# Attention b: sums over keys and transposed tiles share three PSUM banks in turn, large tiles are asked for two rounds later, and the last head pair runs in another order with two tiles by DRAM instead of four

## The chip, the core and the metric

One core of a Trainium2 chip runs the whole program. TensorE (PE) multiplies and writes PSUM, VectorE (DVE), ScalarE (ACT) and GpSimd (POOL) work elementwise, and SyncE (SP) issues most transfers. Each engine runs its own instructions in order and waits on semaphores. The metric is the device time of the program in microseconds, median of the runs.

## The reference, cut

Four layers run over 1024 tokens of width 256: attention a, a feed-forward layer, attention b, the same feed-forward layer again. The change lies in the middle of attention b (16 heads, causal). There the kernel works with the keys in a compressed form, so that the weighted sum over keys is taken over 64 numbers per token.

```python
q = jnp.concatenate([q_c, q_r], axis=-1)
k = jnp.concatenate([k_c, k_r], axis=-1)
scores = jnp.einsum('bhqd,bhkd->bhqk', q, k) * scale
scores = jnp.where(causal[None, None], -jnp.inf, scores)
probs = jax.nn.softmax(scores.astype(jnp.float32), axis=-1).astype(q.dtype)
attn = jnp.einsum('bhqk,bhkd->bhqd', probs, v)
```

## The kernel before

`attend_b` works through 8 head pairs g. Each has 8 query tiles qt of 128 queries, of which tile qt sees qt+1 tiles of keys. A pair's tile is a *unit*, written (g,qt); its two heads are two *steps*, so there are 64 units and 128 steps, 16 steps a pair. The order of the tiles in a pair is the table `FIRST`, `MIDDLE` or `LAST` of the class `OrderB`. "Tiles" of scores, transposes or sums below means blocks of 128 keys of one head (of sums: of a unit, for both heads).

The work of a step: PE makes the scores (L2164 to L2166, and the causal mask, L2168) in a ring of four PSUM banks, one bank for up to four tiles and two for more; DVE takes the row maximum (L2210); ACT the exponential (L2243) into `prob_b`. The probabilities must then be transposed, so that keys lie on partitions. Units with qt < 4 ("short") are transposed by PE (L2176) into bank 4 or 5, two steps later, and copied by ACT into `pT_b` (L2236). Units with qt >= 4 ("long") go by DRAM: DVE transposes blocks of 32x32 (L2219), SP writes them to `blocks_away` (L2269) and reads them back rearranged into one of two buffers, `pT_long` and `w_vo`, in four transfers (L2278). A read waits until the sum that last used the buffer is done. `w_vo`'s own content is kept in DRAM (`w_away`) and comes back before the last pair (L2261). The sum over keys of a unit (L2194) is then made by PE into bank 6, always this one, and copied by DVE into `oT_b` (L2204).

The order is written out in rounds. In round i each engine does, in this order: PE the extras of the pair (products for the next pair's queries, L1739 to L1741; reciprocals, L1866 and L1881), the scores of step i, the transposes of step i-2, and the sums that `pv_at` lists for round i; DVE the copy of the sums of round i-1, extras, the maximum of step i, the block transpose of step i-1, and in two rounds of a pair the split of the next pair's queries (L1833); ACT the copy of the transposes of step i-2, the copy of the query product (L1747), the exponential of step i. A short unit is summed four rounds after its second step. A long unit waits for a model of time in `OrderB.__init__`, which lets `AWAY` = 13 us pass after its second step and gives it a round without a short sum. In the pairs 2 to 5 this puts (g,4) into round 10 of its own pair, (g,5) into round 14, (g,6) into round 2 of the next pair and (g,7) into round 6.

The lines around the sum are

```python
for u in od.pv_at.get(i, ()):
    if od.pv_of[u] > 1:
        pe.wait_ge(s("o_out"), od.pv_of[u] - 1)
```

so each sum waits until DVE has copied the sum before it.

Of the kernel before, what the change touches and what calls it, by code (L numbers as in the profile page):

```python
# [33 lines left out]
P = 128  # L34
S = 1024
# [2005 lines left out]
class OrderB:  # L2041
# [4 lines left out]
    LONG = 4  # L2046
    FIRST = (0, 1, 2, 3, 4, 5, 6, 7)
    MIDDLE = (0, 4, 1, 5, 2, 6, 3, 7)
    LAST = (7, 6, 0, 5, 1, 4, 2, 3)
    SLOTS = 3  # L2050
    AWAY = 13.0

    def __init__(self):
        pairs = NH // 2
        self.units = [(g, qt) for g in range(pairs)
                      for qt in (self.FIRST if g == 0 else self.LAST if g == pairs - 1 else self.MIDDLE)]
        self.steps = [(u, j) for u in range(len(self.units)) for j in range(2)]
        self.qt_of = [self.units[u][1] for u, _ in self.steps]
        self.NS = len(self.steps)
        self.is_long = [qt >= self.LONG for qt in self.qt_of]  # L2060
        self.n_ch = [1 if q < 4 else 2 for q in self.qt_of]
        self.first_ch = [sum(self.n_ch[:i]) for i in range(self.NS + 1)]
        self.short_before = [sum(not x for x in self.is_long[:i]) for i in range(self.NS + 1)]
        self.long_before = [sum(self.is_long[:i]) for i in range(self.NS + 1)]
        self.long_units = [u for u, (_, qt) in enumerate(self.units) if qt >= self.LONG]
        self.short_units = [u for u, (_, qt) in enumerate(self.units) if qt < self.LONG]


        now, end = 0.0, []
        ready = {}  # L2070
        self.pv_at = {}
        late = list(self.long_units)
        i = 0
        while len(sum(self.pv_at.values(), [])) < len(self.units):
            if i < self.NS:
                now += 0.2 + 0.23 * (self.qt_of[i] + 1)
                end.append(now)
                u, j = self.steps[i]
                if j == 1:
                    ready[u] = now + self.AWAY  # L2080
            if 2 <= i < self.NS + 2 and not self.is_long[i - 2]:
# [4 lines left out]
            for u in here:  # L2086
                now += 0.25 * (self.units[u][1] + 1)
            if here:
                self.pv_at[i] = here
# [4 lines left out]
        self.pv_order = sum((self.pv_at[r] for r in sorted(self.pv_at)), [])  # L2094
        self.pv_of = {u: n + 1 for n, u in enumerate(self.pv_order)}
        self.pairs_out = [max(self.pv_of[u] for u, (h, _) in enumerate(self.units) if h <= g) for g in range(pairs)]

    def short_sum(self, i):
# [396 lines left out]
```

## Time and profile before

| | us |
|---|---|
| median of 3 runs | 764.58 (764.13 to 764.66) |
| the profiled execution | 764.61 |
| its span | 762.8 |
| attention b's loop | 320 to 669.92 |
| PE busy in the span | 632.6 (83%) |
| DVE busy | 505.6 (66%) |
| ACT busy | 397.7 (52%) |

The span is what the profile covers; the rest lies around it. A gap on an engine is worth something only if the work after it could have started earlier, so each gap is followed to the next wait behind it. Times of rows are counted from the start of the span.

### The profile page before, as it was taken

The page shows a single profiled execution, that of the slowest core. Times are in us where ns is not written, and L with a number is a line of the kernel's source. Part 1 is how long each engine was busy: PE and PEld are TensorE (multiplying, and loading weights), DVE is VectorE, ACT ScalarE, POOL GpSimd, SP SyncE. Part 2 cuts the span into 40 slices and gives each one's busy share as a digit, 9 for nine tenths or more (in the row PEclk, how much of TensorE's full clock was granted, in tenths as well). Part 3 has the DMA queues.
Part 4 walks back from the last instruction along what each step waited for, and adds up shares of the span by engine and source line. Part 5 has one row for each costly group of instructions (what it writes and reads, how often), then busy time and mean ns, then how long its engine had stood idle before and what let it go on. Part 6 is the DMA issues. An engine that isn't in the chain of part 4 may idle for free. (4 is left out here: it accounts for less than half of the span.)

```text
span 762.8 us, 12692 instructions
## 1 busy us (share of the span) xinstructions
PE 632.6 (83%) x4588; PEld 446.5 (59%) x4588; DVE 505.6 (66%) x924; ACT 397.7 (52%) x833; POOL 182.9 (24%) x157
## 2 busy tenths in 40 slices
PE   3999889998678789796698989898888867778886
PEld 2655434333467647574566666666666555567775
DVE  5665878893876864767466666767575763447866
ACT  1556757786279532354345545545454532533784
POOL 4001211121133000172233415251614302223300
PEclk9998989999899999799899989999999985988998
DMA  3000120000290010227866757676767767700001
GB/s 124 1 2 2 39 76 2 3 3 0 60 348 2 7 66 15 84 90 193 206 168 177 194 144 190 184 181 171 196 174 183 192 196 188 197 12 1 1 1 55
DMA packets 64633, 78.73 MB, mean 103 GB/s; under 512 B 5820, under 2 KB 57276, under 8 KB 63932
## 3 DMA queue, kind: packets, MB, share of 16 engines
q1 hardware_dynamic: 62812, 73.41, 35.3%
q10 hardware_dynamic: 1760, 4.52, 2.2%
q8 instruction: 37, 0.61, 0.3%
q14 instruction: 24, 0.20, 0.1%
HBM read 42.92 MB, written 30.41 MB: 96 GB/s over the span
## 5 line engine op out<-in xcount | busy, mean ns | idle before, releaser
L2243 ACT ACTIVATE prob_b<-banks,nmax 128x128 f32<-128x128 f32 (+7 forms) x128 | 94.7, 740 | 92.2 <-DVE nmax L2210 90.9
L2210 DVE TENSOR_REDUCE nmax<-banks 128x1 f32<-128x128 f32 (+7 forms) x128 | 94.7, 741 | 60.4 <-PE banks L2168 60.1
L591 DVE TENSOR_REDUCE nmp<-banks 128x2 f32<-128x1024 f32 (+3 forms) x96 | 87.8, 953 | 21.1 <-PE banks L480 16.9
L2164 PE MATMUL banks<-k_hl,q_hl 128*128 128x512 f32 (+2 forms) x192 | 77.9, 406 | 14.5 <-ACT prob_b L2243 8.4
L687 ACT ACTIVATE pT_a<-banks 128x512 f32<-128x512 f32 (+3 forms) x136 | 58.4, 482 | 29.2 <-PE banks L504 28.3
L2165 PE MATMUL banks<-k_hl,q_hl 128*128 128x512 f32 (+2 forms) x192 | 69.3, 361 | 0.0
L2166 PE MATMUL banks<-k_hl,q_hl 128*128 128x512 f32 (+2 forms) x192 | 69.2, 360 | 0.0
L2236 ACT ACTIVATE pT_b<-banks 128x128 f32<-128x128 f32 (+3 forms) x64 | 27.8, 435 | 79.2 <-PE banks L2176 75.2
L1768 POOL TENSOR_TENSOR qs<-xn,cos 128x512 f32<-128x512 f32 x28 | 35.7, 1276 | 103.2 <-ACT xn L1747 102.9
L2194 PE MATMUL banks<-w_vo,c_tok 128*64 128x128 f32 x440 | 34.3, 318 | 31.3 <-DVE oT_b L2204 17.5
L385 POOL TENSOR_SCALAR_AFFINE_SELECT pT_a<-pT_a 128x512 f32<-128x512 f32 x32 | 22.5, 707 | 151.2 <-ACT pT_a L687 128.4
L2164 PEld LDWEIGHTS banks<-k_hl,q_hl 128*128 128x128 f32 x192 | 38.0, 198 | 32.1 <-issue 12.7
L2194 PEld LDWEIGHTS banks<-w_vo,c_tok 128*64 128x64 f32 x440 | 29.9, 162 | 34.7 <-DVE oT_b L2204 22.7
L1810 POOL TENSOR_TENSOR qs<-qs 64x1024 f32<-64x1024 f32 x14 | 33.3, 2375 | 67.9 <-issue 66.3
L504 PE MATMUL banks<-qT,kT 64*128 64x512 f32 (+3 forms) x192 | 41.5, 438 | 8.2 <-ACT pT_a L687 3.4
L2204 DVE COPY oT_b<-banks 128x128 f32<-128x128 f32 x64 | 18.0, 281 | 41.6 <-PE banks L2194 41.5
L2219 DVE STREAM_TRANSPOSE x<-prob_b 128x640 f32<-128x640 f32 (+3 forms) x43 | 44.4, 1032 | 1.7 <-DMA blocks_away<-x 1.7
L518 PE MATMUL banks<-pT_a,v_a 128*32 128x512 f32 (+3 forms) x384 | 42.0, 518 | 0.7 <-ACT pT_a L687 0.4
L504 PEld LDWEIGHTS banks<-qT,kT 64*128 64x128 f32 x192 | 19.2, 192 | 39.2 <-ACT pT_a L687 16.4
L2166 PEld LDWEIGHTS banks<-k_hl,q_hl 128*128 128x128 f32 x192 | 38.3, 200 | 4.7
L473 PE MATMUL banks<-kT,qT 64*128 64x512 f32 (+3 forms) x192 | 38.9, 418 | 2.6 <-DVE nmp L591 1.6
L2165 PEld LDWEIGHTS banks<-k_hl,q_hl 128*128 128x128 f32 x192 | 38.4, 200 | 4.6
(311 smaller groups left out, 1415.6 us busy)
## 6 DMA issues: line engine op xcount, KB each, us to landing
w_vo<-blocks_away SPq DMA_DIRECT2D x28, 256.0 KB, 5.2
pT_long<-blocks_away SPq DMA_DIRECT2D x28, 224.0 KB, 4.5
blocks_away<-x SPq DMA_DIRECT2D x11, 512.0 KB, 3.3
w_vo<-blocks_away SPq DMA_DIRECT2D x28, 192.0 KB, 4.9
pT_long<-blocks_away SPq DMA_DIRECT2D x28, 160.0 KB, 3.6
blocks_away<-x SPq DMA_DIRECT2D x10, 448.0 KB, 4.3
blocks_away<-x SPq DMA_DIRECT2D x11, 384.0 KB, 2.7
qs<-xn ACTq DMA_DIRECT2D x28, 128.0 KB, 4.3
```

What stands on the lines that cost most here:

```text
L473: ins = pe.matmul(out[:, j, 0:n], k.qT[r, 2 * g + p, qt * P:(qt + 1) * P], k.kT[r, 2 * g + p, c * BANK:c * BANK + n], start=True, stop=not ...
L504: pe.matmul(exp_bank(i, j)[:, 0:BANK - q0], k.kT[r, 2 * g + p, kt * P:(kt + 1) * P], k.qT[r, 2 * g + p, half * BANK + q0:(half + 1) * BANK ...
L518: ins = pe.matmul(summed()[32 * j:32 * j + 32, q0:BANK], k.v_a[:, kt, 4 * g + j, :], k.pT[:, i % w.SLOTS, j, 0:BANK - q0], start=(kt == 0) ...
L591: dve.tensor_reduce(k.nmp[:, u % 2, ch, qt % 4, 2 * p:2 * p + 2], max_banks(i)[:, :, 0:n], AX.X, ALU.max, negate=True).then_inc(s("max"), 1)
L687: act.activation(out[:, j, :], exp_bank(i, j)[:, 0:BANK - q0], ACT.Exp).then_inc(s("exp"), 1)
L2164: pe.matmul(bank, hi, k.k_hi[:, c0:c0 + n], start=True, stop=False)
L2165: pe.matmul(bank, hi, k.k_lo[:, c0:c0 + n], start=False, stop=False)
L2166: ins = pe.matmul(bank, lo, k.k_hi[:, c0:c0 + n], start=False, stop=not last)
L2194: ins = pe.matmul(k.ps[KVL * jj:KVL * (jj + 1), 6, 0:P], k.c_tok[:, b, :], p, start=(b == 0), stop=(b == qt))
L2210: dve.tensor_reduce(k.nmax[:, qt_of[i], h:h + 1], scores_of(i), AX.X, ALU.max, negate=True).then_inc(s("max"), 1)
L2219: dve.transpose(staged(m).rearrange("p i (b r) -> p b i r", r=32), probs_of(m, 0, (qt_of[m] + 1) * P).rearrange("p (b i r) -> p b i r", i= ...
L2243: act.activation(probs_of(i, 0, (qt_of[i] + 1) * P), scores_of(i), ACT.Exp, bias=k.nmax[:, qt_of[i], h:h + 1], accum_out=k.den[:, qt_of[i] ...
```

## The change

Four things change, all in `OrderB` and `attend_b`.

1. Banks 4, 5 and 6 are one ring (`RING`). Transposed tiles (one use per bank of up to four tiles) and sums take them in turn, in PE's order. Each use waits for the copy out of the bank's last use, three uses before: ACT's (`out`) if that was a transpose, DVE's (`o_out`) if it was a sum.
2. `LAG` = 16 us takes the place of `AWAY` = 13, and at most one unit is summed in a round. In the pairs 1 to 5 (g,6) is summed in round 4 of the next pair instead of 2, (g,7) in round 8 instead of 6; (6,6) goes from round 114 to 115, (6,7) from 116 to 119; (g,4) and (g,5) stay, but for (1,4), which goes from 24 to 26. (0,4), (0,5), (0,6), (0,7) move from rounds 15, 18, 20, 22 to 18, 20, 22, 23.
3. The last pair's order is 0,7,1,6,2,5,4,3 instead of 7,6,0,5,1,4,2,3, and only its tiles 7 and 6 go by DRAM. Tiles 5 and 4 are transposed by PE, two uses of the ring for each step, and copied by ACT into the buffer that they would have been read into.
4. (7,7) is summed in round 122 instead of 118, (7,6) in 126 instead of 122. The loop has 133 rounds instead of 134.

The core of the diff:

```diff
-    LAST = (7, 6, 0, 5, 1, 4, 2, 3)
+    LAST = (0, 7, 1, 6, 2, 5, 4, 3)
+    AWAY, AWAY_LAST = (4, 5, 6, 7), (7, 6)
-    AWAY = 13.0
+    LAG = 16.0
+    RING = (4, 5, 6)
...
-            here = [self.steps[i - 4][0]] if self.short_sum(i) else []
-            if late and late[0] in ready and not here and (ready[late[0]] <= now or i >= self.NS + 4):
-                here.append(late.pop(0))
+            if 4 <= i < self.NS + 4 and not self.is_away[i - 4] and self.steps[i - 4][1] == 1:
+                due.append(self.steps[i - 4][0])
+            u = None
+            for v in due:
+                if v in self.small or not any(x < v for x in late):
+                    u = v
+                    break
+            if u is not None:
+                due.remove(u)
+            elif late and late[0] in ready and (ready[late[0]] <= now or i >= self.NS + 4 or
+                                                any(v in self.large and v > late[0] for v in due)):
+                if not any(v in self.large and v < late[0] for v in due):
+                    u = late.pop(0)
...
+        uses = []
+        for r in range(self.rounds):
+            if 2 <= r < self.NS + 2 and not self.is_away[r - 2]:
+                uses += [("turn", self.turned_before[r - 2] + c) for c in range(self.n_ch[r - 2])]
+            if r in self.pv_at:
+                uses.append(("sum", self.pv_at[r]))
+        self.bank = {x: self.RING[n % 3] for n, x in enumerate(uses)}
+        self.before = {x: uses[n - 3] for n, x in enumerate(uses) if n >= 3}
...
+    def ring_free(pe, use):
+
+        what, n = od.before.get(use, ("none", 0))
+        if what == "turn":
+            pe.wait_ge(s("out"), n + 1)
+        elif what == "sum":
+            pe.wait_ge(s("o_out"), od.pv_of[n])
...
-                    if n >= 2:
-                        pe.wait_ge(s("out"), n - 1)
-                    for b in range(qt_of[i - 2] + 1):
-                        ins = pe.transpose(k.ps[:, 4 + n % 2, b * P:(b + 1) * P], probs_of(i - 2, b * P, (b + 1) * P), k.ident[:, :])
+                    for c in range(od.n_ch[i - 2]):
+                        n = od.turned_before[i - 2] + c
+                        ring_free(pe, ("turn", n))
+                        for b in range(4 * c, min(4 * c + 4, qt_of[i - 2] + 1)):
+                            ins = pe.transpose(k.ps[:, od.bank["turn", n], (b % 4) * P:(b % 4 + 1) * P],
+                                               probs_of(i - 2, b * P, (b + 1) * P), k.ident[:, :])
...
-                    if od.pv_of[u] > 1:
-                        pe.wait_ge(s("o_out"), od.pv_of[u] - 1)
+                    ring_free(pe, ("sum", u))
...
+                    for c in range(od.n_ch[i - 2]):
+                        n = od.turned_before[i - 2] + c
+                        act.wait_ge(s("turned"), n + 1)
+                        if before is not None:
+                            act.wait_ge(s("pv"), od.pv_of[before])
+                        tiles = min(4, qt_of[i - 2] + 1 - 4 * c)
...
+                        act.activation(turned_probs(u, j, 4 * c, tiles), k.ps[:, od.bank["turn", n], 0:tiles * P], ACT.Copy)\
...
-                if not is_long[i]:
+                if not is_away[i]:
```

What this makes of PE's order. The handover from pair 5 to pair 6, rounds 98 to 101, before (`pT_long,c_tok` x14 is the sum of (5,6), `ident,prob_b` a transpose):

```order
L2176 MATMUL banks<-ident,prob_b 128x128
L2194 MATMUL banks<-pT_long,c_tok 64x128 x14
L1739 MATMUL banks<-cp0,aw0 128x512
...
L2168 MATMUL banks<-mask_bf,ident_bf 128x128
L2176 MATMUL banks<-ident,prob_b 128x128
L2164 MATMUL banks<-k_hl,q_hl 128x256
...
L2168 MATMUL banks<-mask_bf,ident_bf 128x128
L1739 MATMUL banks<-cp0,aw0 128x512
```

and in the changed kernel, where L2203 to L2207 are the lines of the scores, L2215 that of the transposes and L2231 that of the sums:

```order
L2215 MATMUL banks<-ident,prob_b 128x128
L1739 MATMUL banks<-cp0,aw0 128x512
...
L2207 MATMUL banks<-mask_bf,ident_bf 128x128
L2215 MATMUL banks<-ident,prob_b 128x128
L2203 MATMUL banks<-k_hl,q_hl 128x256
...
L2207 MATMUL banks<-mask_bf,ident_bf 128x128
L2231 MATMUL banks<-pT_long,c_tok 64x128 x14
L1739 MATMUL banks<-cp0,aw0 128x512
```

The sum of (5,6) stood ahead of the query product and of the scores of steps 99 and 100, and stands behind them now. Rounds 102 to 104 differ in the same way for (5,7).

The end of the loop on PE, before: scores of steps 126 and 127, three tiles or four to a transpose, sums of (7,5), then of (7,2) and (7,3), and (7,4) last:

```order
L2168 MATMUL banks<-mask_bf,ident_bf 128x128
L2176 MATMUL banks<-ident,prob_b 128x128 x3
L2164 MATMUL banks<-k_hl,q_hl 128x512
...
L2168 MATMUL banks<-mask_bf,ident_bf 128x128
L2176 MATMUL banks<-ident,prob_b 128x128 x3
L2194 MATMUL banks<-pT_long,c_tok 64x128 x12
L2176 MATMUL banks<-ident,prob_b 128x128 x8
L2194 MATMUL banks<-pT_b,c_tok 64x128 x14
L2194 MATMUL banks<-w_vo,c_tok 64x128 x10
```

and in the changed kernel, from round 125 on:

```order
L2207 MATMUL banks<-mask_bf,ident_bf 128x128
L2215 MATMUL banks<-ident,prob_b 128x128 x6
L2231 MATMUL banks<-pT_b,c_tok 64x128 x6
...
L2207 MATMUL banks<-mask_bf,ident_bf 128x128
L2215 MATMUL banks<-ident,prob_b 128x128 x5
L2231 MATMUL banks<-w_vo,c_tok 64x128 x14
...
L2207 MATMUL banks<-mask_bf,ident_bf 128x128
L2215 MATMUL banks<-ident,prob_b 128x128 x5
L2231 MATMUL banks<-pT_long,c_tok 64x128 x12
L2215 MATMUL banks<-ident,prob_b 128x128 x8
L2231 MATMUL banks<-w_vo,c_tok 64x128 x10
L2231 MATMUL banks<-pT_b,c_tok 64x128 x8
```

The transposes of steps 123, 124 and 125 are new; the last sums are (7,6), (7,5), (7,4) and (7,3). On SP, the tail of the loop before, from the read of (7,7) on:

```order
L2278 DMA pT_long<-blocks_away 32x4x512 x4
L2269 DMA blocks_away<-x 128x4x224
L2269 DMA blocks_away<-staged 128x4x224
L2278 DMA w_vo<-blocks_away 32x4x448 x4
L2269 DMA blocks_away<-x 128x4x192 x2
L2278 DMA pT_long<-blocks_away 32x4x384 x4
L2269 DMA blocks_away<-staged 128x4x160
L2269 DMA blocks_away<-x 128x4x160
L2278 DMA w_vo<-blocks_away 32x4x320 x4
L2282 DMA x<-x_away 128x2048
```

and now:

```order
L2323 DMA pT_long<-blocks_away 32x4x512 x4
L2313 DMA blocks_away<-x 128x4x224
L2313 DMA blocks_away<-staged 128x4x224
L2323 DMA w_vo<-blocks_away 32x4x448 x4
L2327 DMA x<-x_away 128x2048
```

The writes and reads of (7,5) and (7,4) are gone, and `x` comes back right behind the read of (7,6).

## Rows read from the trace of the kernel before

**Rows 1.** Busy time by stretch: start:end, length, engines with (instructions), granted clock, DMA share, GB/s
```profile
400.00:600.00 200.00, 174.55 (x1365) 129.88 (x1366) 134.19 (x207) 102.94 (x231) 74.22 (x50) 0.97 0.70 180
...
600.00:669.92 69.92, 50.30 (x399) 39.47 (x398) 35.82 (x56) 27.75 (x60) 11.24 (x5) 0.80 0.71 191
...
640.18:669.92 29.74, 24.18 (x210) 19.18 (x210) 11.91 (x23) 10.94 (x28) 6.29 (x3) 0.84 0.68 177
...
650.52:661.55 11.03, 10.16 (x100) 7.99 (x99) 6.41 (x12) 7.98 (x21) 3.98 (x2) 1.00 0.66 169
```

**Rows 2.** Waits of 400 to 600: engine, line, releaser: us in total, times, longest
```profile
PE banks L2194 <- DVE oT_b L2204: 14.8, 8, 3.4
...
PE banks L2194 <- DMA w_vo<-blocks_away: 4.0, 5, 1.3
...
PE banks L2176 <- ACT prob_b L2243: 2.3, 5, 0.5
...
PE banks L1739 <- ACT xn L1747: 2.1, 5, 0.4
```

**Rows 3.** Timeline, end of pair 5: start, us, engine, line, operation [idle before <- releaser]
```profile
561.60 2.68 DVE L1833 TENSOR_TENSOR q_hl<-qs,q_hl 128x1024 fp32r<-128x1024 f32 x1 [0.78 <-ACT q_hl L1825]
...
565.40 0.28 DVE L2204 COPY oT_b<-banks 128x128 f32<-128x128 f32 x1
...
565.51 0.69 ACT L2243 ACTIVATE prob_b<-banks,nmax 128x512 f32<-128x512 f32 x1 [3.94 <-DVE nmax L2210]
...
565.73 1.53 PE L2194 MATMUL banks<-w_vo,c_tok 128*64 128x128 f32 x24 [3.33 <-DVE oT_b L2204]
...
567.19 0.50 PE L2164 MATMUL banks<-k_hl,q_hl 128*128 128x512 f32 x1
...
568.70 0.23 PE L2168 MATMUL banks<-mask_bf,ident_bf 128*128 128x128 bf16 x1
...
571.62 1.11 ACT L2243 ACTIVATE prob_b<-banks,nmax 128x1024 f32<-128x1024 f32 x1 [1.61 <-DVE nmax L2210]
...
572.88 0.50 PE L2164 MATMUL banks<-k_hl,q_hl 128*128 128x512 f32 x1 [0.39 <-ACT prob_b L2243]
```

**Rows 4.** Timeline, end of pair 2, where the clock fell
```profile
442.24 2.83 PE L2194 MATMUL banks<-w_vo,c_tok 128*64 128x128 f32 x24 [3.30 <-DVE oT_b L2204]
...
449.36 1.11 ACT L2243 ACTIVATE prob_b<-banks,nmax 128x1024 f32<-128x1024 f32 x1 [0.21 <-DVE nmax L2210]
...
451.55 0.50 PE L2164 MATMUL banks<-k_hl,q_hl 128*128 128x512 f32 x1
```

**Rows 5.** Timeline of PE, handover from pair 5 to pair 6
```profile
579.90 1.12 PE L1739 MATMUL banks<-cp,aw 128*128 128x512 f32 x2 [0.42 <-ACT xn L1747]
...
584.07 0.44 PE L2176 MATMUL banks<-ident,prob_b 128*128 128x128 f32 x2 [0.46 <-ACT prob_b L2243]
...
585.47 1.97 PE L2194 MATMUL banks<-w_vo,c_tok 128*64 128x128 f32 x32 [0.96 <-DMA w_vo<-blocks_away]
```

**Rows 6.** Timeline of PE, handover from pair 0 to pair 1
```profile
379.61 3.63 PE L2194 MATMUL banks<-w_vo,c_tok 128*64 128x128 f32 x32 [3.07 <-DMA w_vo<-blocks_away]
...
383.17 1.12 PE L1739 MATMUL banks<-cp,aw 128*128 128x512 f32 x2
...
385.72 0.39 PE L2176 MATMUL banks<-ident,prob_b 128*128 128x128 f32 x2
```

**Rows 7.** Timeline of PE, last pair and the start of the stage behind
```profile
640.18 3.68 PE L2194 MATMUL banks<-pT_long,c_tok 128*64 128x128 f32 x32 [3.34 <-DMA pT_long<-blocks_away]
...
660.53 1.09 PE L2176 MATMUL banks<-ident,prob_b 128*128 128x128 f32 x8
...
666.91 2.40 PE L2194 MATMUL banks<-w_vo,c_tok 128*64 128x128 f32 x20 [2.99 <-DMA w_vo<-blocks_away]
...
669.95 4.19 PE L1069 MATMUL banks<-q_hl,aw 128*128 128x256 f32 x21 [0.65 <-PEq L2145]
...
678.84 2.73 PE L1069 MATMUL banks<-q_hl,k_hl 128*128 128x256 f32 x21
```

More of the change, by code:

```diff
@@ L2066, in __init__ @@
[L2066 to L2072, printed above, removed]
+        self.turned_before = [sum(n for n, x in zip(self.n_ch[:i], self.is_away) if not x) for i in range(self.NS + 1)]
+        self.away_before = [sum(self.is_away[:i]) for i in range(self.NS + 1)]
+        self.small = [u for u, (_, qt) in enumerate(self.units) if qt < 4]
+        self.large = [u for u, (_, qt) in enumerate(self.units) if qt >= 4]
@@ L2073, in __init__, with place, plan @@
+        self.plan()
+    def place(self, u):
+        units = self.small if u in self.small else self.large
+        n = units.index(u)
+        return n % 2, units[n - 2] if n >= 2 else None
+    def plan(self):
+        now, ready, late, due, self.pv_at, done = 0.0, {}, list(self.away_units), [], {}, 0
         i = 0
-        while len(sum(self.pv_at.values(), [])) < len(self.units):
+        while done < len(self.units):
             if i < self.NS:
                 now += 0.2 + 0.23 * (self.qt_of[i] + 1)
-                end.append(now)
@@ L2087, in __init__ @@
+            if u is not None:
+                self.pv_at[i] = u
                 now += 0.25 * (self.units[u][1] + 1)
-            if here:
-                self.pv_at[i] = here
+                done += 1
             if i < self.NS and i % 16 in (1, 3, 5, 7):
@@ L2093, in __init__ @@
         self.rounds = i + 1
[L2094 to L2098, printed above, removed]
-        return 4 <= i < self.NS + 4 and not self.is_long[i - 4] and self.steps[i - 4][1] == 1
+        order = [self.pv_at[r] for r in sorted(self.pv_at)]
+        self.pv_of = {u: n + 1 for n, u in enumerate(order)}
+        self.pairs_out = [max(self.pv_of[u] for u, (h, _) in enumerate(self.units) if h <= g) for g in range(NH // 2)]
+        uses = []
[6 more added lines that the diff above has]
+        self.before = {x: uses[n - 3] for n, x in enumerate(uses) if n >= 3}
 def attend_b(nc, k, queries):
     s, od = queries.s, queries.order
-    units, steps, qt_of, first_ch, NS, is_long = od.units, od.steps, od.qt_of, od.first_ch, od.NS, od.is_long
+    units, steps, qt_of, first_ch, NS, is_away = od.units, od.steps, od.qt_of, od.first_ch, od.NS, od.is_away
     SLOTS = od.SLOTS
-    slots_per_short = 2
-    long_at = {u: n for n, u in enumerate(od.long_units)}
-    short_at = {u: n for n, u in enumerate(od.short_units)}
+    away_at = {u: n for n, u in enumerate(od.away_units)}
     def scores_of(i):
```

85 lines of the change are left out of this document (42 added, 43 removed).

## The prediction

> **What bounds the kernel now.** I read the stretches first [rows 1]. Attention b's loop runs from 320 us to 669.92; that stretch is all that the change touches. In 400 to 600 TensorE (PE) is busy for 174.55 of 200 us, VectorE (DVE) for 134.19, ScalarE (ACT) for 102.94: PE leads, but 25 us of it are idle. From 600 on it is worse: 50.30 busy of 69.92, at a granted clock of 0.80. So the question is which idle time goes. The waits of 400 to 600 [rows 2] put 14.8 us on "sum over keys waits for the copy of the sum before it" (`L2194 <- DVE oT_b`), 4.0 on a sum that waits for its tile from DRAM, 2.3 on transposes and 2.1 on query products that wait for ACT.
>
> The largest must be followed further. One pair's end is spelled out in [rows 3]: PE finished the transposes of round 94 at 562.4 and could have summed unit (5,5), but bank 6 was full. DVE stood in a 2.68 us subtraction (561.60), then in a product and a row maximum, and copied bank 6 out only at 565.40. PE started at 565.73, after 3.33 us idle. But what comes after that sum? The scores of step 95 need the exponential of step 93, which ACT started at 565.51 and which takes 0.69: they could not start before 566.2, and did at 567.19. And the scores of step 98 (572.88) waited again, 0.39 us, for the exponential of step 95, which began at 571.62 because DVE came to its maximum that late, after the subtraction for the next head. None of these DVE and ACT times hangs on the sum. So the 3.33 us lie beside a DVE chain that ends later: without the bank wait PE reaches step 98 about 0.9 us sooner and waits 1.3 instead of 0.4.
>
> **The change part by part.**
>
> *C, the ring of three banks.* There are five such waits in 400 to 600, one a pair, 1.80 to 3.35 us and 14.0 together, and a sixth of 3.47 behind them; their sum would be 17.5 us. By the argument above they are worth nothing in the pairs that meet the 0.39 wait at the end. In two pairs the clock fell in the gap (24 matmuls took 2.83 us instead of 1.53 at 442.24), and there PE came late: the scores started at 451.55 where their exponential was done at 450.47 (449.36 + 1.11) [rows 4]; the other such pair gives as much. C is 0 to 2.2 us; I take 1.0. New waits of the ring: a transpose may now wait for a DVE copy. The tightest is step 93's transpose, which takes the bank of the sum of round 93, copied by 565.68, while PE gets there at about 568.0: 2.3 us to spare.
>
> The Trainium skill (Perfetto Trace Analysis, section Optimizing Tensor Performance, Matmuls) wants independent matmul groups to rotate through different PSUM banks, so that the evacuation of one overlaps the matmuls of the next. By that rule the 17.5 us would go whole; it is the second rival below. The rows show the bank wait, and behind it another that the ring doesn't touch.
>
> *B, the sums of the large tiles asked for two rounds later.* In pair after pair (g,6) goes from round 2 of the next pair to round 4, and (g,7) from round 6 to 8. The PE work is the same, but it now stands behind scores that feed DVE and ACT. At one handover [rows 5]: 0.42 before a product that waits for ACT's copy of the product before it (ACT had stood behind a transpose that PE made only after the sum), 0.46 before a transpose that waits for its exponential, 0.96 for the tile from DRAM. With (5,6) behind the scores of two more steps, each of the first two gets a sum of seven tiles as cover (1.7 us, as eight take 1.97), and (5,7), which landed at 585.4, is asked for two rounds or some 5 us later. What is next there is PE's own work, with no wait until the next pair's end. Over the five handovers of 400 to 600 the rows give 4.0 + 2.3 + 2.1 and the 0.8 that is left of 14.8 after the five long ones: 9.2. The floor is the DRAM wait alone, 4.0. I take 7.5. The SP queue is not held up: the read of (6,5) waits for the end of sum (5,7), which now ends near 588.7 on this trace's scale, as early as the write before that read has landed; a read that comes a little late falls into the pair's end, where PE waits anyway.
>
> *A, the first handover.* (0,6) and (0,7) waited for DRAM, (0,7) for 3.07 us, and it ran at the lower clock: 3.63 us [rows 6] where eight tiles take 1.97 [rows 5]. (0,4), (0,5), (0,6) and (0,7) go from rounds 15, 18, 20, 22 to 18, 20, 22, 23. x_away and w_away are under way there, so I leave the landing of (0,7) at 379.6: what PE can put before it is the work of round 23, which ran from 383.17 to 386.1 after it, 3.0 us. The bound above adds the lost clock (1.7 us in the last sum), the one below is 0, if landings move with the sums that free the buffers. I take 2.5.
>
> *D, the last pair.* Units (7,5) and (7,4) are now turned by PE. Removed: 4 block transposes of DVE, 4 writes, 8 reads and the wait of 2.99 us at the very end for (7,4) [rows 7]. Added: 22 transposes on PE, at 1.09 us for 8 [rows 7] 3.0 us, and 8 copies on ACT, each bounded by the exponential over a bank, 0.69 [rows 3]: at most 5.5 us, beside PE. The order is 0,7,1,6,2,5,4,3 instead of 7,6,0,5,1,4,2,3. The DRAM queue isn't shorter where it matters: the read of (6,7), the return of all of w_vo and the two writes of (7,7) are still one pile on the queue before (7,7)'s read, which landed at 640.18 after 3.34 us of waiting [rows 7]. DVE reaches these writes no sooner (two smaller units come before). So I hold 640.2 as an anchor: sum (7,7) starts then, before in round 118, now in round 122. After it 24 tiles of scores are left instead of 34, 33 transposes instead of 19, 33 tiles of sums instead of 36. With 1.74 us for 8 tiles of scores (567.19 to 568.93 [rows 3]), 1.09 for 8 transposes [rows 7] and 1.97 for 8 tiles of a sum [rows 5] that is -2.2, +1.9 and -0.7. Idle time: PE was busy for 24.18 of the 29.74 us to 669.92 [rows 1], 5.6 idle; I keep 2.5 for the tail (copies of (7,4) wait for sum (7,6), then an exponential, a transpose, a copy, a sum): -3.1. Sum (7,4) took 2.40 at the lower clock [rows 7] where five tiles at 1.97 for eight take 1.2: -1.2. Together -5.3; the two spreads of the reciprocals, which now lie before the anchor, round it to 6.0. Bounds: 3 (all idle stays, the rest of the sum) and 10 (the anchor comes 3.5 us earlier).
>
> The Trainium skill (TensorE: Matmul & The Clock Gate, section PE-mode transpose) says that the full clock doesn't engage for transposes. In 650.52 to 661.55 the granted clock was 1.00 [rows 1], and 8 transposes in it took 1.09 us [rows 7], so the trace disagrees for transposes among matmuls. By that rule the new last rounds would run at 1.2 GHz; that is the third rival.
>
> *E, the stage behind.* Its first 21 matmuls took 4.19 us [rows 7] after the idle end; the like 21 at 678.84 took 2.73, 1.5 less. With PE busy to the end I take 1.0 (0 to 1.5). The rest of the program, 93 us, moves as it is.
>
> **Sum.** 1.0 + 7.5 + 2.5 + 6.0 + 1.0 = 18.0 us off the profiled execution's 764.61 (span 762.8, 1.8 around it; the median of the runs is 764.58): 746.6.
>
> **The rivals.** (1) *DMA takes the place.* DMA's share is 0.70 already [rows 1]; if each handover waits for tiles as long as before, only D and E and a little of A stay: about 9 us, 755.6. For: DRAM waits stand at every handover. Against: the waits for tiles are 4.0 us in five handovers, 1.3 at most, and the tiles are asked for some 5 us later. (2) *The ring is worth its full waits*, 17.5 instead of 1: 730. Against it stand the rows of [rows 3]. (3) *The last pair gives nothing*: its transposes run at the lower clock (33 transposes and 33 sum tiles at half speed add about 6 us), 753. (4) *Slower: the ring gives DVE's lateness to the transposes.* Before, no transpose waited for DVE. If DVE copies the sum of round 93 more than 2.3 us later than now, step 93's transpose waits, behind it the scores of step 96 and the next pair's products, and the pile of DVE work (561.60 to 571.6) moves into the dense part. Priced at the 3.3 us that it replaces, for six handovers 20 us, and with B gone too: 764.6 + 20 - 10 = 775. It decides from 2.3 us of delay on; half of that price gives about 765. (5) *It does nothing*: the sums only trade places, 764.
>
> **Chances.** Forecast 0.63 (range of its own 740 to 752); rival 1 0.15; rival 2 0.05; rival 3 0.06; rival 4 0.08; rival 5 0.03. For 8 in 10: 740 up to rival 1 with its lower bounds, 757. A difference under 0.2% (1.5 us) can't be told from none; faster by more than that has 0.89 (the first four), within it 0.03, slower 0.08.
>
> **What the profile will show.** Ring: no `oT_b` wait above 1 us before sums, but in its place a wait of 1 to 2.5 us of the scores (`L2164` of before) for an exponential, once per pair. Handover: the waits for ACT's product copy and for DRAM under 1 us together per pair, pairs of about 39.5 us instead of 41.2 (565.73 to 606.92, where the next such sum starts). Last pair: sum (7,7) still waits for DRAM, 3 to 6 us; no wait for DRAM at the end; loop's end about 17 us before 669.9. Wrong if the exponentials' wait grows to the full 3.3 us in every pair with B gone, if a transpose waits for `oT_b`, or if (7,7) lands much earlier or later than the work before it.

## The result and the profile after

The changed kernel took 735.80 us (median, 732.16 to 740.88) against 764.36 of the kernel before: ratio 0.9641, 95% interval 0.9566 to 0.9717. Timed again on another occasion it stood at 0.9593 (0.9568 to 0.9618). The forecast was 746.6, range 740 to 757: the sign was right, the size too small, and the time lies below the range. The profiled execution took 738.83 (span 737.0), 25.8 us less than the one of before; the sum below is made between these two. Ratios below leave out two executions in a slower state, 736.88 us of the first kernel with `LAG` 18 and 750.71 us of the one with POOL's add put ahead; the latter is a profiled one, and from its trace I take only who ran beside whom.

To compare like with like I cut both traces at the start of DVE's row maximum of step 34 and of step 98. Between them lie four middle pairs with the same work. Two stretches follow: from there to the loop's end, and the last part of it, from the start of sum (7,7). Busy time by stretch, kernel before (a cut that rows 1 don't have):

```profile
409.64:574.47 164.83, 143.16 (x1112) 106.29 (x1112) 111.27 (x170) 84.10 (x189) 59.95 (x41) 0.97 0.70 179
574.47:669.64 95.17, 73.49 (x580) 56.69 (x580) 51.34 (x83) 40.34 (x89) 23.39 (x14) 0.86 0.72 192
```

The same of the changed kernel, and its last 19 us, which answer to the 29.74 us row of [rows 1]:

```profile
411.84:564.25 152.41, 138.84 (x1114) 103.52 (x1113) 106.49 (x169) 84.33 (x189) 59.99 (x41) 0.99 0.75 194
564.25:645.98 81.73, 69.52 (x602) 53.26 (x600) 46.96 (x79) 43.14 (x97) 23.43 (x14) 0.96 0.70 189
627.14:646.30 19.16, 17.80 (x194) 14.60 (x195) 5.74 (x11) 10.19 (x24) 4.19 (x2) 1.00 0.48 125
```

Up to step 34 the changed kernel is 2.2 us later, not earlier. The four pairs are 12.4 us shorter, the rest of the loop 13.4, the stage behind 2.1 (93.16 to 91.02). In the four pairs PE's idle time (length less busy) went from 21.7 to 13.6 us. But PE's *busy* time for the same matmuls went down too, from 143.2 to 138.8: the granted clock was 0.99 in place of 0.97. So about a third of the gain there comes from matmuls that ran faster, at the higher clock. A second profile of the changed kernel (736.75 us) shows how far such a part can move: its four pairs took 155.0 us, 140.4 busy and 14.6 idle, and step 34 came at 410.12. A difference of one or two us between two traces means little by itself.

PE's waits in 400 to 600 of the changed kernel, to be held against [rows 2]:

```profile
PE banks L2203 <- ACT prob_b L2287: 10.2, 10, 2.3
PE banks L2231 <- DMA pT_long<-blocks_away: 7.0, 5, 2.4
PE banks L2203 <- issue: 1.5, 1, 1.5
PE banks L2231 <- DMA w_vo<-blocks_away: 0.6, 2, 0.4
```

The 14.8 us for `oT_b` are gone, those for ACT's product copies too. In their place scores wait for an exponential, two waits a pair on average, and once a pair sum (g,4) waits for its DRAM tile, a sum that the change left in its round. The pair's end that answers to [rows 3], timeline of the changed kernel:

```profile
545.78 0.61 ACTq L2020 DMA_DIRECT2D qs<-xn  x1
...
548.26 2.38 POOL L1810 TENSOR_TENSOR qs<-qs 64x1024 f32<-64x1024 f32 x1 [3.06 <-issue]
...
552.84 1.23 DVE L1833 TENSOR_TENSOR q_hl<-qs,q_hl 128x1024 fp32r<-128x1024 f32 x1 [0.78 <-ACT q_hl L1825]
...
553.56 1.53 PE L2231 MATMUL banks<-w_vo,c_tok 128*64 128x128 f32 x24
...
556.13 0.50 PE L2203 MATMUL banks<-k_hl,q_hl 128*128 128x512 f32 x1 [1.04 <-ACT prob_b L2287]
...
562.66 0.50 PE L2203 MATMUL banks<-k_hl,q_hl 128*128 128x512 f32 x1 [0.91 <-ACT prob_b L2287]
```

Sum (5,5) starts with no wait, and the two waits for exponentials stand where the prediction put them (1.3 us foreseen for the second, 0.91 measured). What it had not foreseen is the split, the first of the pair's two subtractions for the next queries: 1.23 us, where [rows 3] has 2.68. In the kernel before, POOL's rope add (a part of the rotation of the next queries) ran beside it. The add needs a transfer that ACT issues, the swap, in two parts; SP's read of a large tile went out between them. The last row is the second split of that pair, of the same shape and with no add beside it:

```profile
554.94 1.94 SPq L2278 DMA_DIRECT2D w_vo<-blocks_away  x4
...
555.47 0.61 ACTq L2020 DMA_DIRECT2D qs<-xn  x1
...
560.83 2.37 POOL L1810 TENSOR_TENSOR qs<-qs 64x1024 f32<-64x1024 f32 x1 [7.89 <-issue]
...
569.02 1.23 DVE L1833 TENSOR_TENSOR q_hl<-qs,q_hl 128x1024 fp32r<-128x1024 f32 x1 [2.22 <-ACT q_hl L1825]
```

The add there follows ACT's swap transfer by 5.4 us and starts 0.77 us ahead of the split; now it follows by 2.5 us and is over 2.2 us before it. In the changed kernel the read goes out behind the swap:

```profile
547.10 1.80 SPq L2323 DMA_DIRECT2D w_vo<-blocks_away  x4
```

The six handovers of each trace can be compared in this way. Before, the read went out 0.5 to 1.2 us ahead of the swap's second part, and that part took 4.1 to 5.8 us to land. In the changed kernel it goes out 0.5 to 1.3 us behind it in five handovers, and the swap lands after 2.4 us. The exception is the first handover: the read is 0.4 us ahead, the swap takes 5.5 us, and POOL's add meets the split, which it did not do before. Before:

```profile
398.23 1.23 DVE L1833 TENSOR_TENSOR q_hl<-qs,q_hl 128x1024 fp32r<-128x1024 f32 x1 [0.78 <-ACT q_hl L1825]
```

and in the changed kernel:

```profile
398.16 2.36 POOL L1810 TENSOR_TENSOR qs<-qs 64x1024 f32<-64x1024 f32 x1 [13.14 <-issue]
...
398.67 2.93 DVE L1833 TENSOR_TENSOR q_hl<-qs,q_hl 128x1024 fp32r<-128x1024 f32 x1 [0.78 <-ACT q_hl L1825]
```

No run changes the order of read and swap alone, so that this order sets the landing is read from the traces and not tested. PE at the end of the loop and the start of the stage behind, which answers to [rows 7]:

```profile
627.14 1.97 PE L2231 MATMUL banks<-pT_long,c_tok 128*64 128x128 f32 x32 [2.94 <-DMA pT_long<-blocks_away]
...
637.39 1.75 PE L2231 MATMUL banks<-w_vo,c_tok 128*64 128x128 f32 x28 [0.58 <-DMA w_vo<-blocks_away]
...
642.13 1.40 PE L2215 MATMUL banks<-ident,prob_b 128*128 128x128 f32 x8
...
646.30 2.73 PE L1069 MATMUL banks<-q_hl,aw 128*128 128x256 f32 x21 [0.66 <-PEq L2184]
```

### The profile page after: what moved, and what is told of

The parts are those of the page before. It is cut to its first block and busy times, and to the rows that moved or that the text cites. A ratio compares the mean times of both kernels' runs of the same rounds, so it can differ in the third digit from the quotient of the medians.

```text
span 737.0 us, 12732 instructions
## 1 busy us (share of the span) xinstructions
PE 622.9 (85%) x4610; PEld 438.5 (59%) x4610; DVE 498.3 (68%) x920; ACT 400.5 (54%) x841; POOL 183.0 (25%) x157
## 5 line engine op out<-in xcount | busy, mean ns | idle before, releaser
L2287 ACT ACTIVATE prob_b<-banks,nmax 128x256 f32<-128x256 f32 (+7 forms) x128 | 94.9, 741 | 93.4 <-DVE nmax L2249 92.1
L2249 DVE TENSOR_REDUCE nmax<-banks 128x1 f32<-128x256 f32 (+7 forms) x128 | 95.2, 745 | 56.0 <-PE banks L2207 55.8
L2203 PE MATMUL banks<-k_hl,q_hl 128*128 128x512 f32 (+2 forms) x192 | 77.9, 406 | 26.2 <-ACT prob_b L2287 17.6
L2203 PEld LDWEIGHTS banks<-k_hl,q_hl 128*128 128x128 f32 x192 | 37.8, 197 | 45.7 <-ACT prob_b L2287 21.3
L2258 DVE STREAM_TRANSPOSE x<-prob_b 128x1024 f32<-128x1024 f32 (+3 forms) x40 | 41.7, 1041 | 6.5 <-DMA blocks_away<-x 3.6
L2205 PEld LDWEIGHTS banks<-k_hl,q_hl 128*128 128x128 f32 x192 | 38.3, 200 | 4.6
L1775 POOL TENSOR_TENSOR xn<-xn,sin 64x512 f32<-64x512 f32 x28 | 36.3, 1297 | 2.2
L2231 PE MATMUL banks<-pT_long,c_tok 128*64 128x128 f32 x392 | 26.6, 288 | 11.3 <-DMA pT_long<-blocks_away 10.0
```

The costliest lines, as they stand in the source:

```text
L1775: pool.tensor_tensor(w, w, k.sin[KVL:P, half * BANK:(half + 1) * BANK], ALU.mult).then_inc(s("q_sin"), 1)
L2203: pe.matmul(bank, hi, k.k_hi[:, c0:c0 + n], start=True, stop=False)
L2205: ins = pe.matmul(bank, lo, k.k_hi[:, c0:c0 + n], start=False, stop=not last)
L2249: dve.tensor_reduce(k.nmax[:, qt_of[i], h:h + 1], scores_of(i), AX.X, ALU.max, negate=True).then_inc(s("max"), 1)
L2258: dve.transpose(staged(m).rearrange("p i (b r) -> p b i r", r=32), probs_of(m, 0, (qt_of[m] + 1) * P).rearrange("p (b i r) -> p b i r", i= ...
L2287: act.activation(probs_of(i, 0, (qt_of[i] + 1) * P), scores_of(i), ACT.Exp, bias=k.nmax[:, qt_of[i], h:h + 1], accum_out=k.den[:, qt_of[i] ...
```

## The experiments

Each edit is made in the kernel before or in the changed one. "Times" are medians with the ratio to the kernel before, timed beside it. The first two groups are a factorial: ring, later sums and last pair, each alone and each undone. "Idle" is PE's in the four pairs, length less busy.

**One part alone.** The kernel before is, in its order and its waits, the changed kernel's code with these lines:

```diff
-    LAG = 16.0
+    LAG = 13.0
-    LAST = (0, 7, 1, 6, 2, 5, 4, 3)
-    AWAY, AWAY_LAST = (4, 5, 6, 7), (7, 6)
+    LAST = (7, 6, 0, 5, 1, 4, 2, 3)
+    AWAY, AWAY_LAST = (4, 5, 6, 7), (4, 5, 6, 7)
-        self.bank = {x: self.RING[n % 3] for n, x in enumerate(uses)}
-        self.before = {x: uses[n - 3] for n, x in enumerate(uses) if n >= 3}
+        turns = [x for x in uses if x[0] == "turn"]
+        sums = [x for x in uses if x[0] == "sum"]
+        self.bank = {x: 4 + n % 2 for n, x in enumerate(turns)}
+        self.bank.update({x: 6 for x in sums})
+        self.before = {x: turns[n - 2] for n, x in enumerate(turns) if n >= 2}
+        self.before.update({x: sums[n - 1] for n, x in enumerate(sums) if n >= 1})
```

The ring alone leaves out the last eight lines of it, the later sums alone the two on `LAG`, the last pair alone the four on `LAST` and `AWAY_LAST`.

> The kernel before with one edit: sums and turned tiles take banks 4, 5 and 6 in turn. Order of the sums, last pair and tiles by DRAM stay as before. The theory of the prediction (term C): where a pair ends, PE's waits for bank 6 lie beside a later chain on DVE, so the ring alone gives 0 to 3 us, 761 to 764 us, and the 3.3 us waits for oT_b turn into waits of the next scores for exp. The rival of the prediction that the ring is worth all of its waits: 14 to 17 us, 747 to 750 us. A third case, the ring passes DVE's lateness on to the transposes: 765 us or more.

> The kernel before with one edit: blocks that went by DRAM are asked for later (LAG 16 in place of 13), so that most sums of large tiles stand two rounds later. Banks as before (sums in bank 6 alone), last pair in its old order with four tiles by DRAM. If the later sums carry the gain by themselves (terms A and B of the prediction, and the earlier query products behind them, by which POOL's rope add is over before DVE's split begins): 8 to 13 us, 751 to 756 us, and the splits of the middle pairs take 1.23 us in place of 2.7. If they need the ring, since bank 6 is copied out only in the DVE chain: under 4 us, 760 us or more, with waits for oT_b of 2 us and more left where a pair ends.

> The kernel before with one edit: the last pair takes its tiles in the new order and turns tiles 4 and 5 on TensorE, only tiles 7 and 6 go by DRAM. Banks and the place of the other sums as before. Theory: the last pair's gain is its own and is 10 to 14 us, as the two traces show it from the scores of step 98 to the loop's end (13.4 us) and behind it (2.2 us): 750 to 755 us, with the granted clock at 1.00 behind the sum of tile 7 of the last pair. Rival: half of it came from how the pair before it ended and from the ring, and alone it is the 6 us of the prediction (term D): 757 to 760 us, the clock still under 0.95.

| | time, us | ratio (95%) | four pairs | PE busy | idle |
|---|---|---|---|---|---|
| before | 764.84 | 1 | 164.8 | 143.2 | 21.7 |
| ring alone | 766.77 | 1.0027 (1.0007 to 1.0048) | 169.1 | 147.5 | 21.7 |
| later sums alone | 746.02 | 0.9764 (0.9729 to 0.9799) | 155.0 | 137.9 | 17.1 |
| last pair alone | 754.20 | 0.9866 (0.9833 to 0.9899) | 166.1 | 143.6 | 22.6 |

The ring alone gains nothing; it loses 0.3%. By its time that is the third case of the expectation, 765 us or more. Its waits in 400 to 600 show another picture than that case:

```profile
PE banks L2203 <- ACT prob_b L2287: 10.3, 8, 2.3
PE banks L2231 <- DMA w_vo<-blocks_away: 8.7, 9, 2.6
PE banks L2215 <- ACT prob_b L2287: 2.3, 5, 0.5
PE banks L1739 <- ACT xn L1747: 2.1, 5, 0.4
```

The 14.8 us for the bank turned into 10.3 for exponentials and 4.7 more for DRAM tiles, and the idle time of the four pairs is the same to 0.1 us. No transpose waits for a copy of DVE; those for ACT's exponentials stay at the 2.3 us of [rows 2]. So the prediction's argument for term C holds. The later sums alone are the largest part, 18 us, where 8 to 13 were expected; the last pair alone gives 10.6, inside its 10 to 14. Sums of ratios: +0.3 -2.4 -1.3 = -3.4%, where the whole change has -3.6 to -4.1%.

**One part undone.**

> The changed kernel with one part undone: turned tiles keep banks 4 and 5, sums bank 6 with its copy-out awaited. Later blocks and the new last pair stay. If the three parts add up, the ring costs 1.9 us here too, as it did alone, and this kernel is faster than the changed one: 735 us. Theory: alone the ring only handed DVE's lateness on, but with later sums behind it it is worth something (the pairs between the scores of step 34 and 98 took 152.4 us with it and 155.0 us without it): 738 to 740 us. The prediction's term C (1.0 us, up to 2.2) lies with the theory.

> The changed kernel with one part undone: LAG is 13 again, so that the sums of large tiles stand two rounds earlier; ring and new last pair stay. If the parts add up (before 764.8, ring +1.9, last pair -10.6): 756 us, and DVE's first split is at 2.6 us or more again in most pairs. If later sums are only worth their 18 us while bank 6 is waited for: 745 us.

> The changed kernel with one part undone: the last pair has its old order with four tiles by DRAM; ring and later blocks stay. If the parts add up (764.8 +1.9 -18.8): 748 us. If the ring is worth 2.6 us beside later sums: 743 us. From the last scores to the loop's end it should take 11 to 13 us again where the changed kernel takes 5.8.

| changed kernel | time, us | ratio (95%) | four pairs | PE busy | idle |
|---|---|---|---|---|---|
| whole, timed twice | 735.80, 736.39 | 0.9641, 0.9593 | 152.4, 155.0 | 138.8, 140.4 | 13.6, 14.6 |
| without the ring | 733.68 | 0.9599 (0.9545 to 0.9653) | 152.0 | 136.3 | 15.8 |
| without later sums | 756.83 | 0.9880 (0.9834 to 0.9927) | 169.4 | 148.9 | 20.5 |
| with the old last pair | 747.82 | 0.9756 (0.9710 to 0.9802) | 152.6 | 138.7 | 14.0 |

Undoing the ring costs nothing, against an expectation of 738 to 740 us if it were worth something here. Two more pairs of rows say the same: with the last pair alone 0.9866, with ring and last pair 0.9880; with the later sums alone 0.9764, with ring and later sums 0.9756. In the kernel without the ring PE waits 18.1 us for `oT_b` in 400 to 600, more than before, and it is as fast: the same place, filled by another wait. Undoing the later sums costs 18 to 22 us, undoing the last pair 9 to 12. Where POOL's add is left alone, each kernel with `LAG` 13 has at least four of the seven first splits stretched to 2.6 to 3.0 us, and each with 16 at most two that are longer than 1.23: it is the later sums that keep POOL's add off the split.

**POOL's add and DVE's split.** First in the kernel before:

```diff
             pool.wait_ge(s("q_sin"), 2 * h)
+            pool.wait_ge(s("q_lo"), h + 1)
             self.rope(pool, h + 1)
```

> The kernel before with one edit: POOL's second rope add of each pair waits until DVE's first split (q_hl) of that pair is over, so that the two never run side by side. Nothing else moves. Theory: the split took 2.7 us in place of 1.23 in four of five pairs because POOL's add ran beside it, and DVE's chain sets the pair's end, so 1.45 us a pair are gained: 5 to 9 us, 756 to 760 us. Rival: DVE's extra time lies beside waits for other things, or the add now disturbs what comes next on DVE (a transpose of blocks or a copy): 0 to 2 us, 762 to 765 us, though the split falls to 1.23 us. Second rival: the split is slow for a reason of its own and stays at 2.7 us.

758.49 us, 0.9917 (0.9888 to 0.9947): 6.3 us from one wait, as the first theory said. All first splits take 1.23 us, and the four pairs 160.6 us with 18.2 idle.

The same wait together with the later sums:

> The kernel before with two edits: blocks asked for later (LAG 16), and POOL's second rope add held until DVE's first split is over. Alone they gave 18.0 and 6.4 us. If the freed split is a part of what the later sums give, nothing is added: 745 to 747 us. If they are two gains, 739 to 741 us. The later sums alone still left two splits of 2.21 and 1.82 us, so up to 1.6 us can come in either case.

744.74 us, 0.9761 (0.9732 to 0.9790), where the later sums alone have 0.9764. Nothing is added that these intervals (about 0.3% each way) could show, though two splits (2.21 and 1.82 us) were still stretched with the later sums alone. So the freed split is a part of what the later sums give: about 6 of their 18 us, by the run before.

Then the other way, in the changed kernel: the add is made to meet the split, by a wait for `q_hi`, which ACT sends when the split may start too.

```diff
+            pool.wait_ge(s("q_hi"), h + 1)
             self.rope(pool, h + 1)
```

> The changed kernel with one edit: POOL's second rope add of each pair waits until ACT has written the high part that DVE's first split reads, so that add and split start together, as they did in four of five pairs of the kernel before. Nothing else moves. Theory (POOL's add stretches DVE's split from 1.23 to 2.7 us, and DVE's chain sets the pair's end): six pairs by 1.45 us, 8.7 us more, 742 to 746 us, with every first split near 2.7 us. Rival: in the changed kernel PE has work ahead there, and the stretch is hidden but for the wait for exp: 736 to 739 us.

736.75 us, 0.9625 (0.9576 to 0.9674), as the changed kernel. Neither theory was tested, since no split was stretched. Its timeline shows who was:

```profile
549.53 1.22 DVE L1833 TENSOR_TENSOR q_hl<-qs,q_hl 128x1024 fp32r<-128x1024 f32 x1 [0.78 <-ACT q_hl L1825]
...
549.62 3.34 POOL L1810 TENSOR_TENSOR qs<-qs 64x1024 f32<-64x1024 f32 x1 [9.23 <-ACT q_hl L1825]
```

DVE came 0.09 us ahead and kept its 1.22; POOL's add was longer by 1.0. So I put the add ahead, behind the exponential of the step:

```diff
+            pool.wait_ge(s("exp"), self.PER * (h // 2 - 1) + 13)
             self.rope(pool, h + 1)
```

> The changed kernel with one edit: POOL's second rope add of each pair waits for the exp of the pair's step 12, which ends about 1.1 us before DVE's first split starts, so that the add is under way when the split comes, as in the kernel before (there 0.77 us ahead). The last trial started the two together, and then it was POOL's add that was stretched (2.4 to 3.3 us) while the split stayed at 1.23 us: that says whoever comes first keeps what they share. If so, every first split is at 2.7 us here. If DVE's chain still sets the pair's end, six pairs by 1.45 us cost 8.7 us, 743 to 746 us. If the later sums gave PE enough work ahead, most of it is hidden: 735 to 739 us.

```profile
560.24 2.38 POOL L1810 TENSOR_TENSOR qs<-qs 64x1024 f32<-64x1024 f32 x1 [6.94 <-ACT prob_b L2288]
...
561.09 2.60 DVE L1833 TENSOR_TENSOR q_hl<-qs,q_hl 128x1024 fp32r<-128x1024 f32 x1 [0.78 <-ACT q_hl L1825]
```

741.73 us, 0.9714 (0.9684 to 0.9743), 0.7 to 1.2% above the changed kernel: 6 to 9 us for six stretched splits, a little under the 743 to 746 us of the expectation and above the 739 of its rival, so DVE's chain still sets most of the pair's end there.

**What the ring is worth when DRAM doesn't wait.** The changed kernel with the sums (g,4) and (g,5) of the pairs 2 to 6 one round later, with and without the ring. `LAG` 18 moves a few others too: (0,4) to (0,7) by one or two rounds, (1,6) and (1,7) by two, (7,7) by one.

```diff
-    LAG = 16.0
+    LAG = 18.0
```

> The changed kernel with LAG 18 in place of 16: the sums of tiles 4 and 5 of the middle pairs stand one round later, those of 6 and 7 where they were. With the ring, PE waits 7.0 us in five waits between 400 and 600 us for the DRAM tile of a tile 4. If these waits set the time: they are gone, 3 to 7 us less, 729 to 733 us. If PE then waits in their place for exp (DVE's chain): 734 to 738 us.

> The changed kernel with LAG 18 and without the ring. With the ring LAG 18 took 729.3 us, its four middle pairs 145.2 us. If the ring is worth something only once no large sum waits for its DRAM tile: bank 6 is waited for again at each handover, the pairs go back to about 38 us each (151 to 152 us), 734 to 737 us. If the later sums of tiles 4 and 5 gave it alone, the ring is worth nothing anywhere: 727 to 731 us.

| LAG 18 | time, us | ratio (95%) | four pairs | PE busy | idle |
|---|---|---|---|---|---|
| with ring | 729.26 | 0.9577 (0.9538 to 0.9617) | 145.2 | 137.4 | 7.8 |
| without | 741.95 | 0.9721 (0.9696 to 0.9747) | 156.1 | 140.7 | 15.4 |

Here the ring is worth 1.4%, 11 us. Without it `LAG` 18 is worse than 16 and than both expectations (727 to 731 and 734 to 737 us). PE's waits of 400 to 600 without the ring:

```profile
PE banks L2207 <- ACT prob_b L2291: 11.5, 6, 3.7
PE banks L2235 <- DVE oT_b L2247: 8.8, 9, 1.9
```

and with it:

```profile
PE banks L2203 <- ACT prob_b L2287: 11.5, 9, 2.4
PE banks L1866 <- DVE r L1851: 2.1, 1, 2.1
```

The exponentials' waits are the same 11.5, and the 8.8 for the bank come on top instead of lying beside them. A part of the 11 us, about 4, is one pair of 42.1 us in which the split was stretched again (3.28 us); the other three took 37.8 to 38.3, with the ring 35.9 to 37.5. Why the pile falls there only without the ring I didn't follow.

The Trainium skill (Perfetto Trace Analysis, section Optimizing Tensor Performance, Matmuls) wants independent matmul groups to rotate through banks. Worth by these runs: -0.3% at `LAG` 13, nothing at 16, 1.4% at 18. So in this kernel the rule pays only in one of three orders. That it depends on what else ends as late as the bank is read from the lists of waits; no run isolates it.

**The last pair's two halves**, in the changed kernel: the new order with all four large tiles by DRAM (`AWAY_LAST` as `AWAY`), and the old order with two turned (`LAST` = (7, 6, 0, 5, 1, 4, 2, 3)).

> The changed kernel with half of the last pair's edit undone: its new order stays, but its four large tiles all go by DRAM. Tiles 5 and 4 are then the last large ones and their blocks must come back behind the last scores. If the two turned tiles are what gives the gain: slower than the whole edit by 10 us or more, 746 to 752 us, with PE waiting for DRAM tiles behind the last scores. If the order gives it: 737 to 741 us.

> The changed kernel with the other half undone: the last pair has its old order (tiles 7 and 6 first), but only these two go by DRAM and tiles 5 and 4 are turned on TensorE. If the two turned tiles give the gain: 735 to 739 us. If the order with tile 7 behind tile 0 gives it: 743 to 747 us, near the 747.8 us of the old last pair.

Order alone: 748.21 us, 0.9817 (0.9790 to 0.9844). Turned alone: 742.33, 0.9716 (0.9688 to 0.9744). Old last pair: 0.9756. The order alone gives nothing, the turned tiles at most 0.4% (the intervals overlap), both together 1.1 to 1.6%. So neither expectation of the second run, 735 to 739 or 743 to 747 us, was met: it takes both halves. Each half keeps one long wait. With the order alone the last DRAM tile is late (PE; the profiled execution took 741.57 us, the shortest of its seven):

```profile
644.17 2.40 PE L2231 MATMUL banks<-w_vo,c_tok 128*64 128x128 f32 x20 [5.86 <-DMA w_vo<-blocks_away]
```

With the old order it is DVE that stands, and PE behind it, because four large steps in a row meet three staging slots (`SLOTS`), and a block transpose waits for a write to DRAM:

```profile
616.79 1.11 DVE L2258 STREAM_TRANSPOSE staged<-prob_b 128x896 f32<-128x896 f32 x1 [6.88 <-DMA blocks_away<-staged]
...
619.23 1.01 PE L1866 MATMUL banks<-ident_bf,r 128*6 128x128 bf16 x8 [10.81 <-DVE r L1851]
```

**A faster version.** `LAG` 18 with the ring and with POOL's add held behind the split:

> The changed kernel with LAG 18 and POOL's second rope add held until DVE's first split is over. LAG 18 alone took 729.3 us, with two of seven splits stretched (1.33 and 2.00 us). By the split's share, 0.9 us less at most: 727 to 730 us, no difference that can be measured. Slower than 731 us would say that the held add has a cost of its own.

> The changed kernel itself, timed again beside e18. By its first timing 0.964 of the kernel before, 735 to 737 us. If the ring costs nothing there, it lies at 0.960 to 0.962, the ratio without the ring.

> The same kernel as e16 (LAG 18, ring, rope add held), timed again beside the changed one. By e11 and e16, 0.955 to 0.958 of the kernel before, 5 to 7 us under the changed kernel. If the two lie within 2 us, LAG 18 is no gain over the changed kernel.

729.54 us, 0.9553 (0.9514 to 0.9591); beside the changed kernel on one chip 729.77 against 736.39, 0.9514 (0.9488 to 0.9541) against 0.9593 (0.9568 to 0.9618). It beats the changed kernel by 0.8% and the kernel before by 4.5 to 4.9%. The held add itself shows no difference from `LAG` 18 alone. One more run, the changed kernel without the ring and with the add held:

> The changed kernel without the ring (sums in bank 6, turned tiles in 4 and 5) and with POOL's second rope add held until DVE's first split is over. Without the ring alone it took 733.7 us, with one split of seven at 1.51 us. Nothing is expected beyond that: 732 to 735 us. Should it be slower, holding the add has a cost of its own (the later high part for the second split).

732.99 us, 0.9607 (0.9571 to 0.9643), and 0.9599 without the held add: as expected, nothing.

## Why the prediction was too small

**C, the ring: 1.0 foreseen, about -2 alone, 0 in the changed kernel.** Right in its reasoning: the bank waits lay beside a DVE chain that ends later, and the rival that wanted 17.5 us fell. The slower rival, by which the ring hands DVE's lateness on, has no wait on record: with the ring alone no transpose waits for DVE and idle time is the same. The 4.3 us more of the four pairs are PE's busy time, at a clock of 0.95 in place of 0.97. Three sums of eight tiles took 3.6 us there in place of 1.97, each behind a wait of 1.1 to 2.6 us for its DRAM tile. Whether these waits are what lowered the clock stays open.

**B, the later sums: 7.5 foreseen for five handovers; 12.4 us measured in four pairs between the two profiles (9.9 by the second profile), with C in it, and A and B together 18 us alone, where 10.0 stood.** This is the step that failed most. The prediction said of the pair's end that "none of these DVE and ACT times hangs on the sum". For the wait on the bank this holds. For the place of the sums, which B moves, it does not. The 2.68 us subtraction was 1.23 us of work and 1.45 us of waiting for POOL, and POOL came at that moment because ACT's swap landed late, 5.2 us after its issue in place of 2.4. The trace of before had both rows; I read the duration as a cost instead of asking why its twin at 569.02 took 1.23. One wait on POOL gave 6.3 us, and nothing measurable on top of the later sums. Set against four of the five handovers, B and C had 6.8 us of idle time. Idle time fell by 8.1, and PE's busy time by 4.3, of which the prediction had only the 2.2 us in C's upper bound: the gaps were priced as idle time, but with less idle time the clock stood higher as well.

**A, the first handover: 2.5 foreseen, -2.2 measured (-0.5 by the second profile).** The wait for (0,7) did not shrink: sum (0,7) waited 4.34 us for its DRAM tile at 382.46, where [rows 6] has 3.07, and still ran at the lower clock, 3.68 us. The landing came later too, which was the reason given for the lower bound of 0, and the time came 2.2 below that. The term left out what costs most here: POOL's add now meets the first split of this handover. At the start of the split the changed kernel was 0.44 us late (398.67 for 398.23); the split itself adds 1.70, and step 34 is 2.20 late. So the same collision that B removed from five handovers came into this one. Over the variants (the execution of 750.71 us left aside) the maximum of step 34 came between 406.8 and 412.5 us, with stretched and with clean splits, so the size of this term by itself is not settled.

**D, the last pair: 6.0 foreseen, 10.6 from sum (7,7) to the loop's end, and 2.8 more up to there.** The work after the anchor was right, and so was its kind: (7,7) still waited, 2.94 us, and only 0.58 us of waiting for DRAM stands behind it. With the last pair alone this stretch takes 19.2 us in place of 29.5, at a clock of 1.00, so it is the last pair's own gain. Idle time fell from 5.6 to 1.4 where 2.5 was kept. What was missed is mostly the clock: PE was busy 6.4 us less, and I had allowed 2.2 for it (1.0 of work, 1.2 for one sum). The whole stretch went from 0.84 to 1.00, (7,7) itself from 3.68 to 1.97. The rival by which transposes hold the clock down fell: among matmuls they ran at a granted clock of 1.00. Its price was wrong too: 33 transposes and 33 sum tiles at half speed add 12.6 us by the prediction's own rows (33 x 1.09/8 and 33 x 1.97/8), not about 6. And the anchor was not held by the queue alone: from the scores of step 98 to sum (7,7) it took 64.5 us in place of 67.3. Three things changed there: the granted clock (0.95 in place of 0.87); the first split of the sixth handover, which no term covered (2.81 us at 602.65 before, 1.23 now); and DVE's wait of 5.4 us for a staging slot ahead of a write, which is gone. All seven traces with the old order have a wait of 5.4 to 7.1 us there, those with the new order 0.6 at most. "DVE reaches these writes no sooner" counted units ahead and not slots. By itself each part gives some: 64.8 us with the later sums alone, 65.8 with the last pair alone. How much each of the three gave isn't separated.

**E, the stage behind: 1.0 foreseen, 2.1 measured.** Its first 21 matmuls fell from 4.19 to 2.73, the whole 1.5 of the bound; 0.7 more came later in the stage.

The rival by which DMA takes the place (755.6) was right that such waits come, the 7.0 us of (g,4), and wrong in what they leave: the kernel is 20 us below its time. With sums later by `LAG` 18 and with the ring these waits are gone and the four pairs 7.2 us shorter, though of the whole program only 0.8% was gained against the changed kernel on the same chip (with the add held too). The range was too narrow on the fast side because the bounds took the clock in only at single places (two pairs in C, the last sum in A, (7,4) in D, E), not in the stretches between them, and nowhere the stretched splits.

## What to carry to other kernels

When an instruction takes twice as long as its twin of the same shape, look for what runs beside it before its duration is used as a cost: here the answer was on POOL, and one semaphore wait was worth 6 us. Removing a wait may be worth nothing while another ends as late, and 11 us in another order of the same kernel, as the ring was; so test a part in the combination that is to be kept, not only alone. And a gap can cost more than its length: the same matmuls took 137.4 us with 7.8 us of gaps and 143.2 us with 21.7. The total of the gaps does not settle it, since with the ring alone they took 147.5 us with the same 21.7.

## What the runs showed of the hardware

In these runs a DVE subtraction with two operands in SBUF (128x1024) and a POOL add (64x1024) did not run side by side; the one that started first kept its time, and the other was held until it was over. POOL 0.77 us ahead: DVE 2.68 in place of 1.23, POOL 2.37. POOL 0.85 ahead: 2.60 and 2.38, and so in all six handovers of that run. DVE 0.09 ahead: DVE 1.22, POOL 3.34, again in all six. In the first case 560.83 + 2.37 = 563.20, and 1.08 us later, at 564.28, the split ends. The Trainium skill (SBUF — State Buffer, section SBUF: two separate sides) describes this as an exclusive lock on a port pair that DVE, with two SBUF inputs, and GpSimd share, and which goes to the one that starts first; all three cases agree. A row maximum (from PSUM) and a block transpose on DVE, with one input each, kept their times beside POOL: 1.09 and 1.10 us at 548.36 and 549.37 in the changed kernel, with POOL's add from 548.26 to 550.64.
